# A two-layer transformer with experts: half-size products in three more units, their weight sums kept in DRAM, and a new order

### What is the reference?

```python
def _L1_ffn_ref(x, gate_w, w1, w2):
    n, t, d = x.shape                                  # 8, 512, 256
    e = gate_w.shape[0]                                # 8 experts
    k = int(EXPERT_CAPACITY * t / e)                   # 128 tokens for each
    scores = jnp.einsum('ntd,ed->nte', x, gate_w)
    probs = jax.nn.softmax(scores, axis=-1)
    g, m = jax.lax.top_k(probs.transpose(0, 2, 1), k)
    xin = x[batch_idx, m]
    h = jnp.einsum('nekd,edf->nekf', xin, w1)          # w1: 256 x 1024
    h = jax.nn.gelu(h, approximate=False)
    h = jnp.einsum('nekf,efd->nekd', h, w2)            # w2: 1024 x 256
    out_tok = g[..., None] * h
    return jnp.zeros((n, t, d)).at[batch_idx, m].add(out_tok)
```

### What was edited?

The loads 8 to 10 join the units of seven products, with both of their products; load 11 stays with the plain ones. The sums of the first weight of experts 0 to 2, made after their first load, are written to DRAM, three of them from their buffer of sums and the fourth, which stands in the weight's own buffer, from there. For loads 8 to 10 the queue brings the four back in place of letting GpSimd make them again; the sums of the second weight GpSimd makes anew, for loads 9 and 10 in the unit itself. The tables HEAD, PERIOD and LAST have other orders of the same steps.

```diff
 PERIOD = """
-    mix_t:0 +stats:0 join:0.0 +ga0_load:0 -attend:10 proj:0.2 +norm:0 join:1.0 join:0.1 -weigh:11 turn_vu:0 +feat:0
+    join:0.0 proj:0.2 mix_t:0 -attend:10 +stats:0 join:0.1 +norm:0 join:0.2 +feat:0 join:1.0 turn_vu:0 +kq:0 -weigh:11
...
+NSEVEN = E + FIRST - 1
+KEPT = NSEVEN - E
...
 def seven(m):
 
-    return m < NUNIT and UNITS[m][2] < E
+    return m < NUNIT and UNITS[m][2] < NSEVEN
...
+def kept_at(n):
+
+    return LAST_OF[n] - 1
+
+
+def brought_at(n):
+
+    return LAST_OF[n - 1]
...
             if n == 0:
                 te.wait_ge(k.weights_in[slot(load)], 32 * laps(load))
+                if load >= E:
+                    te.wait_ge(s[f"brought{load - E}"], 48)
...
             elif n == 1:
-                te.wait_ge(s["mixed_w"], 4 * (load + 1))
+                if load < E:
+                    te.wait_ge(s["mixed_w"], 4 * (load + 1))
...
-        elif step == "mix_w" or step == "seven" and n == 1 and new_load(b + 2):
+        elif step == "mix_w" or step == "seven" and n == 1 and new_load(b + 2) and UNITS[b + 2][2] < E:
...
+            if NBUF <= load < NBUF + KEPT:
+                g.wait_ge(s["kept"], 32 * (load - NBUF + 1))
...
-        elif step == "seven" and n == 1 and new_ends(b + 1):
-            load = UNITS[b + 1][2]
+        elif step == "seven" and n == 1 and (new_ends(b + 1) and UNITS[b + 1][2] <= E or new_ends(b) and UNITS[b][2] > E):
+            load = UNITS[b + 1][2] if UNITS[b][2] < E else UNITS[b][2]
...
-            sp.dma_start(ex.w1[i][:, :, :], d["L1_ffn_w1"][e].rearrange("(k p) n -> p k n", p=P)
-                         ).then_inc(k.weights_in[i], 16)
+            w1 = d["L1_ffn_w1"][e].rearrange("(k p) n -> p k n", p=P)
+            if before and before[-1] < KEPT:
+                sp.wait_ge(s["kept"], 32 * (before[-1] + 1))
+            if E <= b < NSEVEN:
+                sp.wait_ge(s["kept"], 32 * KEPT)
+                sp.dma_start(ex.w1[i][:, 0, 0:F // 2], w1[:, 0, 0:F // 2]).then_inc(s[f"brought{b - E}"], 16)
+                sp.dma_start(ex.w1[i][:, 0, F // 2:F], d[f"mixed{b - E}"][:, 3, :]).then_inc(s[f"brought{b - E}"], 16)
+                sp.dma_start(ex.w1[i][:, 1, :], w1[:, 1, :]).then_inc(k.weights_in[i], 16)
+            else:
+                sp.dma_start(ex.w1[i][:, :, :], w1).then_inc(k.weights_in[i], 16)
...
+        elif step == "seven" and n == 0:
+            for load in range(KEPT):
+                if b == kept_at(load):
+                    sp.wait_ge(s["mixed_w"], 4 * (load + 1))
+                    sp.dma_start(d[f"mixed{load}"][:, 0:3, :], ex.w1s[load % NBUF][:, :, :]).then_inc(s["kept"], 16)
+                    sp.dma_start(d[f"mixed{load}"][:, 3, :], ex.w1[slot(load)][:, 0, F // 2:F]).then_inc(s["kept"], 16)
+                if b == brought_at(E + load):
+                    sp.wait_ge(s["chain"], 3 * b + 1)
+                    sp.dma_start(ex.w1s[(E + load) % NBUF][:, :, :], d[f"mixed{load}"][:, 0:3, :]
+                                 ).then_inc(s[f"brought{load}"], 16)
...
+    for load in range(KEPT):
+        d[f"mixed{load}"] = nc.dram_tensor(f"mixed{load}_scratch", [P, 4, F // 2], F32, kind="Internal").ap()
```

More of the change, by code:

```diff
@@ L52 @@
 HEAD = """
[L53 to L72, removed]
@@ L73 @@
-    0turn:5 0weigh:6 2fin0:0 0su:8 0look:3.1 0sw:8 0weigh:7 0term:3 0o_out:1 0attend:5 0turn:6 0sc:8 2stats:2 0w:3.0
-    0attend:6 0w:3.1 0proj:3.4 2norm:2 0su:9 0weigh:8 0turn:7 0su:10 0sw:9 0look:3.2 0sw:10 0sc:9 0sc:10 0attend:7
-    0turn:8 0su:11 0weigh:9 0sw:11 0attend:8 0weigh:10 2feat:2 0o_out:2 0turn:9 0sc:11 0attend:9 0turn:10
+    0silu:0 0x0:0 0cols:0 0stats:0 0mod_load:0 0norm:0 0spare:0 0wqkv_load:0 0turn_c:0 1stats:0 1x0:0 0feat:0 0cols:1
+    0setup:0 1norm:0 0mod_load:1 0rows:0 0kq:0 0kq:1 0turn_c:1 0clear:0 1feat:0 0spare:1 0sc0:0 0sc0:1 0wt0:0 0wt0:1
@@ new lines @@
+    1kq:0 1kq:1 1bias0:0 1silu:0 0v:0 1v:1 1mod_load:0 0tp0:1 0tp0:0 0setup0:0 0sc0:2 0bias0:0 1sc0:0 1mod_load:1 0v:1
+    1v:0 0wt0:2 0tp0:2 0tp0:3 0sc0:3 1cols:0 0pv0:0 0tp0:5 1wt0:0 0tp0:4 0wt0:3 0pv0:1 1sc0:1 1turn_c:0 0spare:2 0pv0:2
+    0tp0:7 0tp0:6 1tp0:0 1tp0:1 1wt0:1 1sc0:2 0pv0:3 0ga0_load:0 1sc0:3 1wt0:2 1tp0:2 1tp0:3 1wt0:3 0spare:3 1pv0:0
+    0out0:0 1cols:1 1pv0:1 0out0:1 1tp0:4 0w0_load:0 1tp0:5 1tp0:7 0stats:1 1tp0:6 1pv0:2 0spare:4 1pv0:3 0feat:1
+    0norm:1 1out0:0 0cn1:0 0gc:0 1out0:1 0sums:0 0cn2:0 0twist:0 1ga0_load:0 0gc:1 0cn3:0 1stats:1 1norm:1 0gc:2
@@ new lines @@
+    0w1_load:0 0cn4:0 0spare:5 1feat:1 0cn1:1 0spare:6 0spare:7 0cn2:1 0cn3:1 0cn4:1 1gc:0 1rows:0 0cn1:2 0spare:8
+    1turn_c:1 1cn1:0 0cn2:2 0tables:0 0cn3:2 0spare:9 0cn4:2 0gate0:0 1twist:0 1cn2:0 0fin0:0 0spare:10 1gc:1 0stats:2
+    1cn3:0 1gc:2 0norm:2 1cn4:0 0spare:11 0mix_t:0 0feat:2 0join:0.0 0join:1.0 2stats:0 0spare:12 1cn1:1 0proj:0.2
+    1cn2:1 0vc:2 1cn3:1 0join:0.1 2bias0:0 0turn_vu:0 2norm:0 0join:0.2 2feat:0 0join:0.3 1cn4:1 1cn1:2 2kq:0 2kq:1
+    1cn2:2 0look:0.0 0term:0 0look:0.1 2sc0:0 0look:0.2 2sc0:1 2v:0 2v:1 1cn3:2 2wt0:0 2wt0:1 0vc:1 0join:1.1 2tp0:0
@@ new lines @@
+    2tp0:1 2sc0:2 0join:1.2 1cn4:2 2pv0:0 0join:1.3 2tp0:3 2tp0:2 0proj:1.2 2wt0:2 2sc0:3 0w:0.0 0w:0.1 2ga0_load:0
+    2pv0:1 0su:1 1gate0:0 2tp0:5 0turn_vu:1 2tp0:4 2x0:0 0su:0 2wt0:3 0sw:0 0look:1.0 0sw:1 2pv0:2 0sc:0 0look:1.1
+    2tp0:6 2tp0:7 0su:2 1fin0:0 0weigh:0 0w:1.0 2pv0:3 0sc:1 0term:1 0sw:2 0sc:2 0look:1.2 0turn:0 2out0:0 0weigh:1
+    2out0:1 0vc:0 0su:3 0vc:3 0join:2.0 0su:4 2stats:1 2norm:1 2feat:1 0attend:0 0sw:3 1stats:2 0sw:4 2cn1:0 2gc:0 0sc:3
+    0weigh:2 0turn:1 2cn2:0 2twist:0 2gc:1 0attend:1 2cn3:0 1norm:2 0w:1.1 2gc:2 2cn4:0 0su:5 1feat:2 2cn1:1 0proj:2.2
@@ new lines @@
+    0join:2.1 0turn_vu:2 0weigh:3 2cn2:1 0turn:2 0join:2.2 0sw:5 0attend:2 2cn3:1 0join:2.3 0turn:3 0look:2.0 0look:2.1
+    0sc:4 0sc:5 0term:2 2cn4:1 0weigh:4 0look:2.2 2cn1:2 0proj:3.3 0o_out:0 0proj:3.1 0proj:3.0 0proj:3.2 2cn2:2 0w:2.0
+    0w:2.1 0weigh:5 2cn3:2 0attend:3 0turn:4 2cn4:2 0su:6 0su:7 0sw:6 0sw:7 0attend:4 2gate0:0 0look:3.0 0sc:6 0su:8
+    0turn:5 0turn_vu:3 2fin0:0 0weigh:6 0term:3 0look:3.1 0sw:8 0sc:7 0attend:5 0w:3.0 0turn:6 0weigh:7 2stats:2 0su:9
+    0w:3.1 0o_out:1 0attend:6 0sw:9 0look:3.2 0sc:8 2norm:2 0weigh:8 0proj:3.4 0turn:7 0su:10 0sw:10 0sc:9 0sc:10
@@ L76 @@
+    0attend:7 0turn:8 0su:11 0weigh:9 0sw:11 0o_out:2 0attend:8 2feat:2 0weigh:10 0turn:9 0sc:11 0attend:9 0turn:10
 """
 PERIOD = """
-    mix_t:0 +stats:0 join:0.0 +ga0_load:0 -attend:10 proj:0.2 +norm:0 join:1.0 join:0.1 -weigh:11 turn_vu:0 +feat:0
-    +bias0:0 join:0.2 +kq:0 +kq:1 join:0.3 -turn:11 look:0.0 look:0.1 look:0.2 term:0 +sc0:0 +sc0:1 -x1_load:0 +wt0:0
-    w:0.0 +v:1 +wt0:1 +v:0 join:1.1 su:1 proj:1.2 join:1.2 su:0 join:1.3 +tp0:0 +tp0:1 sw:0 sw:1 +tp0:2 +tp0:3 +pv0:0
-    w:0.1 -attend:11 +pv0:1 look:1.0 -o_out:3 sc:0 +sc0:2 +sc0:3 sc:1 -out1:0 weigh:0 vc:0 +wt0:2 weigh:1 turn_vu:1 vc:3
@@ L85 @@
[L85 to L89, removed]
@@ L90 @@
-    turn:4 su:7 su:6 sw:6 sw:7 +cn2:2 w:2.1 attend:4 +cn3:2 turn:5 sc:6 sc:7 weigh:6 +cn4:2 o_out:1 attend:5 proj:3.0
-    proj:3.1 su:8 turn_vu:3 turn:6 +gate0:0 look:3.0 term:3 sw:8 sc:8 weigh:7 look:3.1 w:3.0 attend:6 +fin0:0 weigh:8
-    proj:3.4 su:9 +stats:2 turn:7 sw:9 look:3.2 sc:9 attend:7 o_out:2 su:10 turn:8 +norm:2 weigh:9 -probs:0 w:3.1
+    join:0.0 proj:0.2 mix_t:0 -attend:10 +stats:0 join:0.1 +norm:0 join:0.2 +feat:0 join:1.0 turn_vu:0 +kq:0 -weigh:11
+    +kq:1 join:0.3 -turn:11 look:0.0 look:0.1 look:0.2 term:0 +sc0:0 +sc0:1 w:0.0 +v:0 +wt0:0 +v:1 +wt0:1 join:1.1 su:1
@@ new lines @@
+    proj:1.2 join:1.2 +tp0:1 +ga0_load:0 join:1.3 +tp0:0 su:0 +bias0:0 sw:0 sw:1 -x1_load:0 look:1.0 +tp0:3 +tp0:2
+    +pv0:0 -attend:11 -o_out:3 w:0.1 +pv0:1 sc:0 +sc0:2 +sc0:3 weigh:0 sc:1 +wt0:2 -out1:0 -out1:1 vc:1 vc:0 turn_vu:1
+    turn:0 +tp0:5 su:2 vc:3 +wt0:3 vc:2 +tp0:4 +tp0:7 +tp0:6 -stats_t:0 +pv0:2 +x0:0 attend:0 w:1.0 weigh:1 +pv0:3
+    term:1 look:1.1 sw:2 look:1.2 sc:2 +out0:0 su:3 turn:1 join:2.0 -norm_t:0 +out0:1 -feat_t:0 join:2.1 su:4 +stats:1
+    weigh:2 attend:1 sw:3 sw:4 join:2.2 +norm:1 -gate:0 turn:2 join:2.3 +feat:1 sc:3 sc:4 look:2.0 attend:2 +cn1:0
@@ new lines @@
+    o_out:0 weigh:3 +twist:0 +cn2:0 +gc:0 turn:3 +gc:1 -softmax:0 +cn3:0 w:1.1 +gc:2 +cn4:0 weigh:4 look:2.1 attend:3
+    proj:2.2 su:5 +cn1:1 turn_vu:2 +cn2:1 w:2.0 +cn3:1 sw:5 look:2.2 term:2 sc:5 +cn4:1 weigh:5 proj:3.2 proj:3.3 su:7
+    su:6 turn:4 +cn1:2 sw:6 sw:7 +cn2:2 w:2.1 attend:4 +cn3:2 turn:5 sc:6 sc:7 weigh:6 +cn4:2 attend:5 su:8 proj:3.1
+    proj:3.0 turn_vu:3 turn:6 o_out:1 +gate0:0 look:3.0 term:3 sw:8 weigh:7 look:3.1 sc:8 attend:6 w:3.0 weigh:8 su:9
+    +fin0:0 turn:7 +stats:2 proj:3.4 sw:9 look:3.2 sc:9 attend:7 su:10 turn:8 o_out:2 +norm:2 weigh:9 -probs:0 w:3.1
@@ L98 @@
 LAST = """
[L99 to L118, removed]
@@ L119 @@
-    6su:6 7stats:2 6w:2.0 6attend:3 6turn:4 6proj:3.2 5probs:0 experts 6sw:6 6look:2.2 6sw:7 6sc:6 6w:2.1 choice0
```

(68 more changed lines are left out.)

### What does the profiler show before the change?

One profiled execution on the slowest core, in us unless ns is written; L12 is line 12 of the kernel. 1 busy time (PEld: TensorE's weight loads), 2 busy tenths in 40 slices (PEclk: granted clock), 3 DMA queues, 4 the chain that ended last, 5 costly groups with the idle time before them and its releaser, 6 DMA issues.

```text
span 1852.6 us, 34475 instructions
## 1 busy us (share of the span) xinstructions
PE 1826.5 (99%) x12817; PEld 1351.1 (73%) x12817; DVE 1283.5 (69%) x3288; ACT 937.8 (51%) x2000; POOL 762.3 (41%) x832
## 2 busy tenths in 40 slices
PE   8999999999999999999999999999999999999998
PEld 5756666766775677667667665666687899999997
DVE  7687776668576765876686654578565679888861
ACT  4747665566547556655665576455344432333321
POOL 3513344334332443443343324345254445555542
PEclk9999999999999999999999999999999999999999
DMA  4200000001000100000010010021013133333433
GB/s 136 81 26 1 12 29 13 24 1 41 2 24 1 41 13 13 12 30 24 1 41 1 12 35 1 30 69 66 18 27 97 24 98 80 87 84 90 128 81 78
DMA packets 60005, 77.46 MB, mean 42 GB/s; under 512 B 7144, under 2 KB 53120, under 8 KB 59584
## 3 DMA queue, kind: packets, MB, share of 16 engines
q1 hardware_dynamic: 46736, 57.67, 9.4%
q0 software_dynamic: 12288, 16.79, 5.3%
q10 hardware_dynamic: 816, 0.79, 0.1%
HBM read 54.10 MB, written 21.00 MB: 41 GB/s over the span
## 4 chain that ended last, share of the span: by engine, by line
PE 93%; DVE 3%; ACT 2%; issue 1%; DMA 1%; POOL 0%; SPq 0%; ACTq 0%; DVEq 0%; POOLq 0%
PE bank L966 8%; PE bank L1041 7%; PE bank L1293 6%; PE bank L925 6%; PE bank L1209 6%; PE bank L1245 5%; PE bank L1096 4%; PE bank L1203 4%; PE bank L988 4%; PE bank L1065 4%; PE bank L1077 4%; PE bank L1109 3%; PE bank L747 3%; PE bank L913 3%; PE bank L1050 3%; PE bank L1027 2%
## 5 line engine op out<-in xcount | busy, mean ns | idle before, releaser
L2266 POOL TENSOR_TENSOR s<-s,ri 128x256 f32<-128x256 f32 (+3 forms) x128 | 160.9, 1273 | 278.2 <-DVE ri L1952 212.6
L1525 ACT ACTIVATE s<-s,mn 128x128 f32<-128x128 f32 (+3 forms) x256 | 141.0, 553 | 110.9 <-DVE mn L1945 110.8
L1930 DVE SCALAR_TENSOR_TENSOR th<-th,bank 128x384 f32<-128x384 f32 (+1 forms) x192 | 104.3, 593 | 82.4 <-ACT th L1516 81.7
L1041 PE MATMUL bank<-look,term 128*128 128x384 f32 (+3 forms) x512 | 154.9, 437 | 0.5 <-ACT a1a L1407 0.5
L2229 POOL TENSOR_SCALAR look<-look 128x768 f32<-128x768 f32 (+1 forms) x96 | 87.7, 914 | 151.4 <-ACT look L1497 150.3
L1945 DVE CUSTOM_DVE_ANT_0 s<-bank,th 128x128 f32<-128x128 f32 (+3 forms) x256 | 112.2, 486 | 54.0 <-POOL th L2249 20.9
L1959 DVE COPY pT<-bank 128x384 f32<-128x384 f32 (+1 forms) x192 | 105.9, 593 | 61.4 <-PE bank L1077 61.2
L1516 ACT ACTIVATE th<-bank 128x384 f32<-128x384 f32 (+1 forms) x192 | 88.4, 531 | 68.2 <-PE bank L1050 57.9
L1041 PEld LDWEIGHTS bank<-look,term 128*128 128x128 f32 x512 | 83.9, 190 | 49.8 <-issue 35.9
L2249 POOL TENSOR_SCALAR_AFFINE_SELECT th<-th 128x256 f32<-128x256 f32 (+1 forms) x96 | 46.8, 488 | 171.0 <-DVE th L1930 155.7
L2361 POOL DMA_INDIRECT out<-y,indices x32 | 50.9, 1591 | 120.7 <-DVE y L2153 116.3
(11 more groups left out here) (438 smaller groups left out, 4552.7 us busy)
## 6 DMA issues: line engine op xcount, KB each, us to landing
ew<-L_ffn_w SPq DMA_DIRECT2D x22, 1024.0 KB
x1s<-x_scratch SPq DMA_DIRECT2D x8, 512.0 KB, 5.0
out<-x1s SPq DMA_DIRECT2D x8, 512.0 KB, 2.9
xn_scratch<-n_xn SPq DMA_DIRECT2D x8, 512.0 KB, 3.0
x<-L_attn_x SPq DMA_DIRECT2D x7, 512.0 KB, 5.0
x_scratch<-x SPq DMA_DIRECT2D x7, 512.0 KB, 2.8
wqkv<-w_qkv SPq DMA_DIRECT2D x1, 3072.0 KB, 10.2
wqkv<-L_wmod SPq DMA_DIRECT2D x2, 1024.0 KB, 6.9
```

The source lines that it names most:

```text
L1041: te.matmul(banks[i][:, TILE_AT[t]:TILE_AT[t] + w], b1.term[:, h, t * P:(t + 1) * P], b1.look(t)[:, h, :], start=True, stop=(t == 0))
L1525: done = a.activation(sc, sc, ACT.Exp, bias=b1.mn[g % 2][:, m, h:h + 1], scale=-1.0, accum_out=b1.total[g % 2][:, m, h:h + 1])
L2266: done = g.tensor_tensor(sc, sc, b1.ri[u % 2][:, m, :].unsqueeze(2).to_broadcast([P, 2, w]), ALU.mult)
```

### How long did it take before?

| | before |
|---|---|
| median of three runs | 1852.45 us (1852.29 to 1852.62) |
| the profiled execution | 1853.85 us, span 1852.6 us |
| TensorE busy | 1826.5 us, 99% |
| VectorE busy | 1283.5 us, 69% |
| ScalarE busy | 937.8 us, 51% |
| GpSimd busy | 762.3 us, 41% |
| moved by DMA | 77.46 MB, mean 42 GB/s |
| the chain that ended last | TensorE 93%, VectorE 3%, ScalarE 2% |

### What did the forecast say?

The prediction took TensorE, busy 1826.5 of 1852.6 us, to bound the kernel almost everywhere. It summed 1852.4 - 3.3 (units) - 1.6 (orders) = 1847.5 us, with a range of 1841.5 to 1853.0 us.

### What happened to the run time?

The kernel needs nearly the same time, 0.34% less.

The changed kernel takes 1846.08 us (median of seven runs, 1845.23 to 1847.27), the kernel before beside it 1852.36 us (1851.35 to 1853.88): a ratio of 0.9966, 95% interval 0.9957 to 0.9975, or 6.3 us less. The forecast was 1847.5 us. The profiled execution has a span of 1844.8 us.

The account below looks back on a forecast made before the run.

Parts of the forecast that it names:

- Three units at 1.1 us less each, 3.3 us.: End stage: three of the last four units go from 14.36 to 13.23 us each, about 3.3 us off the path.
- Added transfers lie off the path; the last unit's weights are tight, but enough.: Late units: 2 MB of weights want near 7 us; the last unit's have about 13 us left, so no cost.
- GpSimd has room.: Late units: GpSimd's four sums (5.1 us), two scatters and two fetches, about 10.5 us, fit in a 13.2 us unit.
- 1 to 3 us from the new order.: Whole program: reordered steps cut some of TensorE's 26 us idle time; an unsure estimate, 1.6 us in the sum.
- The way to the other side: Batches' stage and last unit: new holes and late weights, some 4 us each, ending near 1857 us; slower given 0.09.

### Why was the prediction right in its time and wrong in part of its sum?

The main cause: the larger part of the 6.3 us comes from the new orders, not from the three units. With the new orders and the old units the kernel took 1848.35 us (4.0 us less), with the new units and the old orders 1850.36 us (2.0 us less); of 11 runs each, all of the first but one (1849.77 us) lie below all of the second (1849.54 to 1853.43 us). TensorE was already busy 99% of the span, and the holes that the new orders closed show in the profiles: 4.5 us of waits for VectorE's copies of the transposed probabilities before, none after.

- **"Three units at 1.1 us less each, 3.3 us."** The mechanism was right: a unit by half-size products repeats every 13.23 us at the end as it did earlier. The size was not. The stage from the first of these units to the end became 2.7 us shorter in the profile (67.9 to 65.3 us), and by the medians the units bring 2.0 to 2.3 us. One wait of 1.13 us at the start of the third late unit, which the sum put at nothing, took the difference and more: with seven eighths of that unit's second weight left out, the wait was gone and the stage took 64.0 us, 3.9 less than before.
- **"Added transfers lie off the path; the last unit's weights are tight, but enough."** The last unit's weights did arrive in time; those of the third late unit did not. Their buffer came free 13.2 us ahead of their use, and kept sums, fetches and scatters moved beside them. Without the greater part of that second weight the time was 1844.58 us. The step that failed was to look only at the last load and to reckon 2 MB at the bursts' speed: the third unit waited for 2.75 MB, its kept sums included, and from 1792.6 to 1806.9 us the queues moved 242 GB/s on the mean.
- **"GpSimd has room."** It had: its four sums take 5.1 us (four of 1.27 to 1.28 us), the last of the second late unit's ends at 1803.45 us, before the third unit begins, and TensorE waits for none of them.
- **"1 to 3 us from the new order."** A guess, of which the sum took 1.6 without a reason; too small, and made of parts that differ in sign. Putting the old last table back cost 3.15 us. Putting the old first table back gained 2.4 us: the new start has 0.8 us more of holes from 46 to 200 us, and the rest of the loss is not located. The repeated table then is worth about 3.5 us (with the new units and the old last table in both, the new first and repeated tables together brought 1.1 us by the medians; to that the 2.4 us are added), a difference of differences and so rough; with it, three waits of 0.87 us are gone. The forecast could have had most of this from the list of TensorE's waits before: the line of VectorE's transposed probabilities alone holds 4.5 us.
- **Why the last table's hole was as long as 1.9 us.** A cast of two numbers per partition took 2.72 us in place of 0.17 and ended with GpSimd's product of 128x1024, and the copies for TensorE stood behind it. Written by the reduction itself, without a cast, in the kernel before, the indices cost 0.15 us, the wait vanished and the kernel took 1849.27 us, 3.1 us less, of which the wait is 1.9. The Trainium skill, page "SBUF — State Buffer", section "Who interferes with whom", says that VectorE and GpSimd share one pair of ports as an exclusive lock, held for a whole instruction, that a cast can take it and that a reduction on this chip does not. The trace agrees: the cast ended with the product at 1462.7 us, and with the reduction alone neither it nor the copies from PSUM were held up beside the product; the next instruction, which reads SBUF, took 1.11 us in place of 0.27 and ended at 1463.0 us, with the product's end at 1462.9. In the kernel after, a cast of 0.51 us ended at 1458.96 us, beside another such product at 1458.93. That the product is what held the first cast is read from these ends: by its records that cast began 0.2 us ahead of the product, and no run moved the product alone.
- **The way to the other side**, new holes in the batches' stage and late weights, 4 us each: both exist, 0.8 us of holes in the first 200 us and 1.1 us of late weights at the end, and are smaller than what was won.

The time, 1846.08 us against 1847.5 forecast, came out near in part by luck: the units were taken too high by about 1 us and the orders too low by about 2.4 us.

### What carries over to other kernels?

When TensorE is busy 99% of the time, list its waits one by one before valuing a new order: each line is a place where an order can win. The waits are no upper bound, as here a wait of 1.9 us taken away brought 3.1 us. A tiny instruction on VectorE can cost microseconds, as the cast here with 2.72 us in place of 0.17, if it is held up beside a long GpSimd instruction and something TensorE needs stands behind it; look for a maximum far over the median of one line, and use a form that is not held up, as the reduction here. When an order is searched for as a whole, try its parts one at a time on the chip: one of three tables here lost 2.4 us that the other two hid.
